# Six of 416 embedding gathers moved from GpSimd's indirect DMAs to row-by-row DMAs on SyncE

## The chip, the cores and the metric

The kernel runs on one core of a Trainium2 chip. A core has five engines that run side by side: PE (TensorE, matrix multiply), DVE (VectorE), ACT (ScalarE), POOL (GpSimd) and SP (SyncE, here only a queue of DMA issues), and 16 DMA engines that they share. Engines wait for each other by semaphores. The metric is the device time of one execution in microseconds, the median of some runs.

## What is computed

The reference is a recommendation model on a batch of 2048 with 26 sparse features. Each feature has a table of 12500 rows of 64 floats. Cut to what matters:

```python
x = dense_inputs                                  # (2048, 13)
for W, b, g, be in bot:                           # 13 -> 512 -> 256 -> 64
    x = _bn(relu(x @ W + b), g, be)               # batch norm over all 2048
embs = vmap(lambda tbl, idx: tbl[idx], ...)(emb_tables, sparse_inputs)   # (2048, 26, 64)
T = concatenate([embs, x[:, None, :]], axis=1)    # 27 vectors per sample
Z = einsum('bnd,bmd->bnm', T, T)
h = concatenate([x, Z[:, iu, ju]], axis=1)        # upper triangle: 351, and x: 64
for W, b, g, be in top:                           # 415 -> 512 -> 256 -> 1
    h = _bn(relu(h @ W + b), g, be)
return sigmoid(h)                                 # (2048, 1)
```

An index below zero counts from the end of the table and is clamped to it, as the reference's indexing does. The lookups are 2048 x 26 = 53,248 rows of 256 B.

## The kernel before

**Gathers.** The batch is cut into 16 parts of 128 samples (`PARTS`), each of two halves h of 64 samples (`UNIT`). One indirect DMA on POOL fetches 128 rows of 256 B, one to each partition: a column `col = 2 * k + h` of `stage` holds their row numbers, for a pair k of tables (13 pairs, `TP`). The lower 64 partitions get table 2k and the upper 64 table 2k + 1. A part takes 26 gathers, all parts 416. In parts 0 to 14 they come from a loop of 5 x 3 (line 320) into three slots of `emb`, with one semaphore for each four pairs. In the last part, number 15 (line 331), they come in another order: all pairs of half 0, then all of half 1, with a semaphore for each half and each of three groups of pairs (`LAST_GROUPS`: 0 to 7, 8 to 11, 12). Behind them on POOL stand only four subtractions of the top net (line 340).

**Row numbers.** DVE makes them from the raw indices (`make_rows`, lines 794 to 798: add 12500 to the negative ones, clamp) and adds the start of the table in `stage_part` (line 802), into one of three slots of `stage`. The first three parts are staged at once; in the loop part i + 3 is staged once part i has been transposed. POOL waits for that with `slot_open` (lines 315 and 325).

**A part in the loop.** PE transposes the gathered rows (line 441), DVE copies them to `TT` (line 853), PE multiplies each sample's 27 vectors by themselves into two `z_bank`s (line 455), DVE and ACT copy these to `Zs` (`take_z`, line 254), and PE runs layer 0 of the top net on it (lines 466 and 469). ACT applies bias and relu (lines 646 and 648), and DVE takes the statistics for the batch norm (line 864).

**The last part** does the same half by half, in an order written out by hand for PE: the transposes of half 0 (line 479), `last_z(0)` (line 493), the first group of transposes of half 1, two matmuls on idle data that keep the clock up (`keep_clock`, line 351), layer 0 of half 0 (lines 504 and 507, with a transpose back at line 516), the other two groups of half 1, `last_z(1)`, and layer 0 of half 1. Each step waits for its semaphores in that order:

```python
for g in range(len(LAST_GROUPS)):
    last_transposes(0, g)
keep_clock(7, z_bank[0])
last_z(0)
last_transposes(1, 0)
keep_clock(2, tr_bank[1])
pe.wait_ge(l0_relu, LAST * K0)
last_layer0_with_back(0)
last_transposes(1, 1)
last_transposes(1, 2)
```

Layer 0 of a half waits until DVE and ACT have copied all of that half's Z. After the last part come layers 1 and 2 of the top net, which need the statistics of all parts.

**SP** issues the twelve loads at the start (lines 288 to 300), then waits for `prob_ready` (line 301) and stores the output (line 302). The bottom net runs on PE, ACT and DVE at the start, while POOL gathers already.

Of the kernel before, what the change touches and what calls it, by code (L numbers as in the profile page):

```python
# [36 lines left out]
I32 = mybir.dt.int32  # L37
U32 = mybir.dt.uint32
ALU = mybir.AluOpType
ACT = mybir.ActivationFunctionType  # L40

P = 128
B = 2048
NF = 26
V = NF + 1
D = 64
VOCAB = 12500
# [8 lines left out]
UNIT = P // 2  # L56
# [3 lines left out]
LAST = PARTS - 1  # L60
LAST_SLOT = LAST % SLOTS
LAST_GROUPS = ((0, 8), (8, 12), (12, 13))
# [7 lines left out]
CHUNKS = B // CHUNK  # L70
CU = CHUNK // UNIT
PW = NF
FIRST_COLS = slice(0, SLOTS * PW)
LATER_COLS = slice(SLOTS * PW, PARTS * PW)

# [16 lines left out]
    return min(ZC, NF - ZC * q)  # L92


def rec_program(nc, idx, table, dense_t, params, identity, bw0, bw1, bw2, tw0x, twx, tw1, out):
    ctx = ExitStack()
    with ctx:
        def sb(name, shape, dt=F32):
            return ctx.enter_context(nc.sbuf_tensor(name, shape, dt))
# [4 lines left out]
        def sem(name):  # L104
            return ctx.enter_context(nc.semaphore(name))


        idx_raw = sb("idx_raw", [P, PARTS * PW], I32)
        idx_neg = sb("idx_neg", [P, PARTS * PW])
        idx_wrapped = sb("idx_wrapped", [P, PARTS * PW])  # L110

        idx_clamped = sb("idx_clamped", [P, (PARTS + SLOTS) * PW])
        table_base = sb("table_base", [P, PW], I32)
        stage = sb("stage", [P, SLOTS, PW], U32)
        emb = sb("emb", [P, SLOTS, TP, 2, D])

        emb_last = emb[:, LAST_SLOT, :, :, :].rearrange("p k h d -> p (k h d)").rearrange(
            "p (h k d) -> p h k d", h=2, k=TP)
# [64 lines left out]
        slot_open = sem("slot_open")  # L183
        part_started = sem("part_started")
        landed = [[sem("landed%d_%d" % (s, g)) for g in range(GROUPS)] for s in range(SLOTS)]
        landed_last = [[sem("landed_last%d_%d" % (h, g)) for g in range(len(LAST_GROUPS))] for h in range(2)]
        transposed = sem("transposed")
        tt_written = sem("tt_written")
# [68 lines left out]
        def last_blocks(g):  # L257

            k0, k1 = LAST_GROUPS[g]
            return [(k, min(k + 2, k1)) for k in range(k0, k1, 2)]  # L260
# [24 lines left out]
        @block.sync  # L285
        def _(sp):

            sp.dma_start(idx_raw[:, FIRST_COLS], idx[:, FIRST_COLS]).then_inc(first_idx_loaded, 16)
            sp.dma_start(idx_raw[:, LATER_COLS], idx[:, LATER_COLS]).then_inc(idx_loaded, 16)
            sp.dma_start(dense_sb[:, :], dense_t).then_inc(bottom_loaded, 16)  # L290
            sp.dma_start(bw0_sb[:, :], bw0).then_inc(bottom_loaded, 16)
            sp.dma_start(par[:, :], params).then_inc(bottom_loaded, 16)
            sp.dma_start(w1_sb["bot"][:, :, :], bw1.rearrange("(k p) n -> p k n", p=P)).then_inc(bw1_loaded, 16)
            for dup in range(2):
                sp.dma_start(bw2_sb[:, :, dup * D:(dup + 1) * D],
                             bw2.rearrange("(k p) n -> p k n", p=P)).then_inc(bw1_loaded, 16)
            sp.dma_start(ident[:, :], identity).then_inc(ident_loaded, 16)
            sp.dma_start(tw0_sb[:, :, :], tw0x).then_inc(top_loaded, 16)
            sp.dma_start(twx_sb[:, :], twx).then_inc(top_loaded, 16)
            sp.dma_start(w1_sb["top"][:, :, :], tw1.rearrange("(k p) n -> p k n", p=P)).then_inc(top_loaded, 16)  # L300
            sp.wait_ge(prob_ready, 1)
            sp.dma_start(out, prob[0:P:QUAD, :, :].rearrange("p a b -> p (a b)")).then_inc(stored, 16)
            sp.wait_ge(stored, 16)


        @block.gpsimd
        def _(pool):

            for e in range(2):
                pool.iota(table_base[e * UNIT:(e + 1) * UNIT, :], pattern=[[2 * VOCAB, TP], [0, 2]],  # L310
                          base=e * VOCAB, channel_multiplier=0).then_inc(base_ready, 1)
            with pool.Fori(0, LOOPS) as it:
                for s in range(SLOTS):

                    pool.wait_ge(slot_open, it * SLOTS + (s + 1))
                    pool.sem_inc(part_started, 1)
                    for k in range(TP):
                        for h in range(2):
                            col = 2 * k + h
                            pool.indirect_dma_start(  # L320
                                out=emb[:, s, k, h, :], out_offset=None, in_=table,
                                in_offset=bass.IndirectOffsetOnAxis(ap=stage[:, s, col:col + 1], axis=0),
                            ).then_inc(landed[s][k // GROUP], 16)

            pool.wait_ge(slot_open, PARTS)
            pool.sem_inc(part_started, 1)
            for h in range(2):
                for g, (k0, k1) in enumerate(LAST_GROUPS):
                    for k in range(k0, k1):
                        col = 2 * k + h  # L330
                        pool.indirect_dma_start(  # L331
                            out=emb_last[:, h, k, :], out_offset=None, in_=table,
                            in_offset=bass.IndirectOffsetOnAxis(ap=stage[:, LAST_SLOT, col:col + 1], axis=0),
                        ).then_inc(landed_last[h][g], 16)


            for n, o in enumerate((0, 2, 1, 3)):
                pool.wait_ge(last_hi, n + 1)
                part = slice(LAST * 2 * UNIT, B)
                pool.tensor_tensor(hidden0["lo"][:, o, part], h0_part[:, o, :], hidden0["hi"][:, o, part],  # L340
                                   ALU.subtract).then_inc(last_lo, 1)
# [3 lines left out]
        def _(pe):  # L345
# [128 lines left out]
            def last_transposes(h, g):  # L474


                pe.wait_ge(landed_last[h][g], (LAST_GROUPS[g][1] - LAST_GROUPS[g][0]) * 16)
                for c, (k, k_end) in enumerate(last_blocks(g)):
                    tr = nc.tensor.transpose(last_tr_bank[g][0:(k_end - k) * D, c * P:(c + 1) * P],  # L479
                                             emb_last[:, h, k:k_end, :].rearrange("p k d -> p (k d)"),  # L480
                                             ident[:, :])
                tr.then_inc(last_transposed, 1)

# [45 lines left out]
# [10 lines that stand above are left out]
            last_back(0, 1, pre0_v, last_relu_v)  # L539
# [166 lines left out]
        def _(dve):  # L706
            def chain(semaphore, count):

                done = [count]

                def step(ins):
                    done[0] += 1
                    ins.then_inc(semaphore, 1)
                    dve.wait_ge(semaphore, done[0])
                return step
# [75 lines left out]
            def make_rows(step, cols):  # L791


                step(nc.vector.tensor_scalar(idx_neg[:, cols], idx_raw[:, cols], 0.0, float(VOCAB),
                                             ALU.is_lt, ALU.mult))
                step(nc.vector.tensor_tensor(idx_wrapped[:, cols], idx_raw[:, cols], idx_neg[:, cols], ALU.add))
                step(nc.vector.tensor_scalar(idx_clamped[:, cols], idx_wrapped[:, cols], 0.0, float(VOCAB - 1),
                                             ALU.max, ALU.min))
# [7 lines left out]
            step = chain(idx_step, 0)  # L806
            make_rows(step, FIRST_COLS)
            dve.wait_ge(base_ready, 2)
# [4 lines left out]

            nc.vector.memset(Zs[:, :, :], 0.0).then_inc(cleared, 1)
            nc.vector.memset(idx_clamped[:, PARTS * PW:(PARTS + SLOTS) * PW], 0.0).then_inc(consts_ready, 1)
            nc.vector.memset(idle_operand[:, :], 0.0).then_inc(consts_ready, 1)
            nc.vector.memset(ones[:, :], 1.0).then_inc(consts_ready, 1)
            nc.vector.memset(eps_col[:, :], EPS).then_inc(consts_ready, 1)
# [177 lines left out]
```

## Time and profile before

| | |
|---|---|
| Median of 3 runs | 583.62 us (583.38 to 583.76) |
| Profiled execution | 583.09 us, its span 581.0 us |
| Mean granted TensorE clock | 0.762 |
| POOL busy | 396.2 us (68%), 426 instructions |
| PE busy | 368.5 us (63%) |
| DVE busy | 238.6 us (41%) |
| ACT busy | 190.0 us (33%) |

Times in the profile count from the span's start. "Idle before" is the time in which an engine stood still ahead of an instruction, and behind the arrow stands what ended it. The granted clock is a share of TensorE's full clock: 1.00 is 2.4 GHz and 0.50 is 1.2 GHz. DMA issues on SP are not counted as busy and appear as the queue SPq.

### The profile page before, as it was taken

The page shows a single profiled execution, that of the slowest core. Times are in us where ns is not written, and L with a number is a line of the kernel's source. Part 1 is how long each engine was busy: PE and PEld are TensorE (multiplying, and loading weights), DVE is VectorE, ACT ScalarE, POOL GpSimd, SP SyncE. Part 2 cuts the span into 40 slices and gives each one's busy share as a digit, 9 for nine tenths or more (in the row PEclk, how much of TensorE's full clock was granted, in tenths as well). Part 3 has the DMA queues.
Part 4 walks back from the last instruction along what each step waited for, and adds up shares of the span by engine and source line. Part 5 has one row for each costly group of instructions (what it writes and reads, how often), then busy time and mean ns, then how long its engine had stood idle before and what let it go on. Part 6 is the DMA issues. An engine that isn't in the chain of part 4 may idle for free.

```text
span 581.0 us, 13877 instructions
## 1 busy us (share of the span) xinstructions
PE 368.5 (63%) x5806; PEld 278.4 (48%) x5827; DVE 238.6 (41%) x640; ACT 190.0 (33%) x509; POOL 396.2 (68%) x426
## 2 busy tenths in 40 slices
PE   6959768678678282735637281735637281767895
PEld 2328437466477161533526171533535170656682
DVE  5772354644634242424223242424234142453622
ACT  4742145425325050413214050413213050454223
POOL 5777777777777777777777777777777777771100
PEclk9999888687587666685859576575859575788998
DMA  8212122222222122222122221212222221220000
GB/s 245 53 26 28 25 29 28 28 29 28 30 28 28 27 28 29 29 27 29 25 29 30 27 29 26 29 27 28 30 29 27 28 27 26 30 27 9 2 0 1
DMA packets 15895, 18.30 MB, mean 31 GB/s; under 512 B 7614, under 2 KB 8894, under 8 KB 15695
## 3 DMA queue, kind: packets, MB, share of 16 engines
q0 software_dynamic: 13312, 13.66, 18.2%
q1 hardware_dynamic: 2524, 3.72, 1.9%
q8 instruction: 53, 0.87, 0.6%
q14 instruction: 6, 0.05, 0.0%
HBM read 17.34 MB, written 0.01 MB: 30 GB/s over the span
## 4 chain that ended last, share of the span: by engine, by line
POOL 66%; issue 22%; PE 7%; DVE 2%; ACT 2%; DMA 1%; POOLq 0%; DVEq 0%; ACTq 0%
POOL emb L320 63%; POOL emb L331 3%; PE l_bank L393 3%; PE l_bank L399 1%; PE l_bank L507 1%; ACT Zs L280 1%; DMA emb<-table,stage 0%; DVE moments_top L743 0%; PE l_bank L554 0%; DMA idx_raw<-idx 0%; PE l_bank L504 0%; PE tr_bank L479 0%; ACT prob L699 0%; DVE stats_t L872 0%; ACT norm_top L588 0%
## 5 line engine op out<-in xcount | busy, mean ns | idle before, releaser
L320 POOL DMA_INDIRECT emb<-table,stage x390 | 369.3, 947 | 121.6 <-issue 118.5
L280 ACT ACTIVATE Zs<-z_bank 27x112 f32<-27x112 f32 (+3 forms) x272 | 92.3, 339 | 209.6 <-PE z_bank L455 203.9
L441 PE MATMUL tr_bank<-ident,emb 128*128 128x128 f32 x195 | 39.7, 331 | 138.6 <-DMA emb<-table,stage 115.2
L254 DVE COPY Zs<-z_bank 27x112 f32<-27x112 f32 (+3 forms) x272 | 88.8, 326 | 47.9 <-PE z_bank L455 42.8
L469 PE MATMUL l_bank<-Zs,tw_sb 128*128 128x128 f32 x840 | 106.2, 279 | 0.0
L469 PEld LDWEIGHTS l_bank<-Zs,tw_sb 128*128 128x128 f32 x840 | 101.9, 197 | 0.0
L853 DVE COPY TT<-tr_bank 128x512 f32<-128x512 f32 (+1 forms) x60 | 55.7, 972 | 108.4 <-PE tr_bank L441 108.0
L441 PEld LDWEIGHTS tr_bank<-ident,emb 128*128 128x128 f32 x195 | 25.7, 162 | 151.0 <-issue 104.7
L455 PE MATMUL z_bank<-TT 64*27 64x26 f32 x3840 | 59.9, 220 | 30.6 <-issue 19.3
L455 PEld LDWEIGHTS z_bank<-TT 64*27 64x27 f32 x3840 | 54.4, 137 | 38.4 <-issue 36.1
L864 DVE BATCH_NORM_STATS2 stats_t<-h_part 128x128 f32 x60 | 17.7, 295 | 111.3 <-ACT hidden_hi L648 111.3
L646 ACT ACTIVATE h_part<-l_bank,par 128x128 f32<-128x128 f32 x60 | 22.0, 367 | 92.2 <-PE l_bank L469 92.2
L351 PE MATMUL tr_bank<-idle_operand 128*128 128x512 bf16 x95 | 41.6, 605 | 5.4 <-issue 5.4
L393 PE MATMUL l_bank<-hidden_hi,w_hi 128*128 128x512 f32 x64 | 26.5, 415 | 7.5 <-DVE w_hi L767 7.5
L409 PE MATMUL l_bank<-hidden,bw_sb 13*128 13x512 f32 x32 | 27.7, 1061 | 5.4 <-DMA par<-params 5.4
L466 PE MATMUL l_bank<-x_all,twx_sb 128*128 x120 | 27.2, 311 | 5.6 <-ACT Zs L280 5.4
L331 POOL DMA_INDIRECT emb<-table,stage x26 | 24.6, 944 | 7.9 <-issue 7.9
L466 PEld LDWEIGHTS l_bank<-x_all,twx_sb 128*128 128x128 f32 x120 | 20.0, 210 | 17.7 <-issue 17.7
L393 PE MATMUL l_bank<-hidden_lo,w_hi 128*128 128x512 f32 x64 | 26.0, 406 | 0.0
L351 PEld LDWEIGHTS tr_bank<-idle_operand 128*128 128x128 bf16 x112 | 13.7, 136 | 22.1 <-issue 20.7
L648 ACT ACTIVATE hidden_hi<-l_bank,par 128x128 f32 x60 | 21.5, 359 | 0.0
L409 PEld LDWEIGHTS l_bank<-hidden,bw_sb 13*128 13x128 f32 x32 | 10.5, 330 | 21.0 <-issue 15.1
(120 smaller groups left out, 276.0 us busy)
## 6 DMA issues: line engine op xcount, KB each, us to landing
emb<-table,stage POOLq DMA_INDIRECT x416, 2.7
tw_sb<-tw0x SPq DMA_DIRECT2D x1, 1792.0 KB, 8.7
bw_sb<-bw SPq DMA_DIRECT2D x1, 512.0 KB
tw_sb<-tw SPq DMA_DIRECT2D x1, 512.0 KB, 11.5
twx_sb<-twx SPq DMA_DIRECT2D x1, 256.0 KB, 9.7
idx_raw<-idx SPq DMA_DIRECT2D x1, 169.0 KB, 2.8
bw_sb<-bw SPq DMA_DIRECT2D x2, 64.0 KB
hidden<-dense_t SPq DMA_DIRECT2D x1, 104.0 KB
```

The source lines that it names most:

```text
L254: last = copy(dst, src[:, :, ZC * q:ZC * q + w])
L280: return nc.scalar.activation(dst, src, ACT.Copy)
L320: pool.indirect_dma_start(out=emb[:, s, k, h, :], out_offset=None, in_=table, in_offset=bass.IndirectOffsetOnAxis(ap=stage[:, s, col:col + ...
L331: pool.indirect_dma_start(out=emb_last[:, h, k, :], out_offset=None, in_=table, in_offset=bass.IndirectOffsetOnAxis(ap=stage[:, LAST_SLOT, ...
L351: nc.tensor.matmul(bank[:, :], idle_operand[:, 0:P], idle_operand[:, :], start=True, stop=True)
L393: nc.tensor.matmul(bank, w1_scaled["hi"][:, k, o * P:(o + 1) * P], hidden0[part][:, k, ch * CHUNK:(ch + 1) * CHUNK], start=(n == 0 and par ...
L409: nc.tensor.matmul(bank, bw0_sb[:, o * P:(o + 1) * P], dense_sb[:, ch * CHUNK:(ch + 1) * CHUNK], start=True, stop=True).then_inc(mm_done[" ...
L441: tr = nc.tensor.transpose(tr_bank[g % 2][:, c * P:(c + 1) * P], emb[:, s, k, :, :].rearrange("p h d -> p (h d)"), ident[:, :])
L455: mm = nc.tensor.matmul(bank[QUAD * j:QUAD * j + V, x * ZM:(x + 1) * ZM], one, one[:, 1:V], start=True, stop=True)
L466: nc.tensor.matmul(acc, twx_sb[:, cols], x_all[:, bass.ds(i * (2 * UNIT), 2 * UNIT)], start=True, stop=False)
L469: mm = nc.tensor.matmul(acc, tw0_sb[:, c, cols], Zs[:, c, :], start=False, stop=(c == ZC - 1))
L853: nc.vector.tensor_copy(TT[:, 0, :, n0:n0 + w].rearrange("p b n -> p n b"), tr_bank[g % 2][:, 0:w * UNIT].rearrange("p (n b) -> p n b", n= ...
```

## The change

The gathers of half 0, pairs 0 to 5, of the last part leave POOL. Their 6 x 128 row numbers come as a small array of its own (`idx_sp`, one partition for a pair, one column for a destination row), which SP loads as its fourth DMA. DVE turns them into row numbers in four instructions, after those of the parts, with the table starts from a third iota on POOL. SP, after its loads, reads 16 row numbers at a time from SBUF into registers and issues one direct DMA of one row of 256 B for each, into a tensor of its own, `emb_sp`: 48 register loads and 768 DMAs. Each pair has one semaphore, which counts 128 x 16. PE's transposes of half 0, group 0 wait for these six semaphores and for the two gathers that POOL still issues for the group. POOL issues 390 + 20 = 410 gathers. SP's wait for `prob_ready` and the store of the output stand behind the row DMAs.

```diff
--- before.py
+++ after.py
@@ -70,6 +70,8 @@
 CHUNKS = B // CHUNK
 CU = CHUNK // UNIT
 PW = NF
+SP_PAIRS = 6
+SP_BATCH = 16
 FIRST_COLS = slice(0, SLOTS * PW)
 LATER_COLS = slice(SLOTS * PW, PARTS * PW)
 
@@ -92,7 +94,7 @@
     return min(ZC, NF - ZC * q)
 
 
-def rec_program(nc, idx, table, dense_t, params, identity, bw0, bw1, bw2, tw0x, twx, tw1, out):
+def rec_program(nc, idx, idx_sp, table, dense_t, params, identity, bw0, bw1, bw2, tw0x, twx, tw1, out):
     ctx = ExitStack()
     with ctx:
         def sb(name, shape, dt=F32):
@@ -112,6 +114,12 @@
         idx_clamped = sb("idx_clamped", [P, (PARTS + SLOTS) * PW])
         table_base = sb("table_base", [P, PW], I32)
         stage = sb("stage", [P, SLOTS, PW], U32)
+        sp_raw = sb("sp_raw", [SP_PAIRS, P], I32)
+        sp_neg = sb("sp_neg", [SP_PAIRS, P])
+        sp_clamped = sb("sp_clamped", [SP_PAIRS, P])
+        sp_base = sb("sp_base", [SP_PAIRS, P], I32)
+        sp_rows = sb("sp_rows", [SP_PAIRS, P], U32)
+        emb_sp = sb("emb_sp", [P, SP_PAIRS, D])
         emb = sb("emb", [P, SLOTS, TP, 2, D])
 
         emb_last = emb[:, LAST_SLOT, :, :, :].rearrange("p k h d -> p (k h d)").rearrange(
@@ -183,6 +191,11 @@
         slot_open = sem("slot_open")
         part_started = sem("part_started")
         landed = [[sem("landed%d_%d" % (s, g)) for g in range(GROUPS)] for s in range(SLOTS)]
+        sp_idx_loaded = sem("sp_idx_loaded")
+        sp_base_ready = sem("sp_base_ready")
+        sp_step = sem("sp_step")
+        sp_rows_ready = sem("sp_rows_ready")
+        landed_sp = [sem("landed_sp%d" % k) for k in range(SP_PAIRS)]
         landed_last = [[sem("landed_last%d_%d" % (h, g)) for g in range(len(LAST_GROUPS))] for h in range(2)]
         transposed = sem("transposed")
         tt_written = sem("tt_written")
@@ -288,6 +301,7 @@
             sp.dma_start(idx_raw[:, FIRST_COLS], idx[:, FIRST_COLS]).then_inc(first_idx_loaded, 16)
             sp.dma_start(idx_raw[:, LATER_COLS], idx[:, LATER_COLS]).then_inc(idx_loaded, 16)
             sp.dma_start(dense_sb[:, :], dense_t).then_inc(bottom_loaded, 16)
+            sp.dma_start(sp_raw[:, :], idx_sp).then_inc(sp_idx_loaded, 16)
             sp.dma_start(bw0_sb[:, :], bw0).then_inc(bottom_loaded, 16)
             sp.dma_start(par[:, :], params).then_inc(bottom_loaded, 16)
             sp.dma_start(w1_sb["bot"][:, :, :], bw1.rearrange("(k p) n -> p k n", p=P)).then_inc(bw1_loaded, 16)
@@ -298,6 +312,16 @@
             sp.dma_start(tw0_sb[:, :, :], tw0x).then_inc(top_loaded, 16)
             sp.dma_start(twx_sb[:, :], twx).then_inc(top_loaded, 16)
             sp.dma_start(w1_sb["top"][:, :, :], tw1.rearrange("(k p) n -> p k n", p=P)).then_inc(top_loaded, 16)
+
+            regs = [sp.alloc_register("sp_row%d" % r) for r in range(SP_BATCH)]
+            sp.wait_ge(sp_rows_ready, 1)
+            for k in range(SP_PAIRS):
+                for p0 in range(0, P, SP_BATCH):
+                    sp.load(regs, sp_rows[k:k + 1, p0:p0 + SP_BATCH])
+                    for p, reg in enumerate(regs, p0):
+                        row = sp.snap(reg, min_val=0, max_val=NF * VOCAB - 1)
+                        sp.dma_start(emb_sp[p:p + 1, k, :], table[bass.ds(row, 1), :]).then_inc(landed_sp[k], 16)
+
             sp.wait_ge(prob_ready, 1)
             sp.dma_start(out, prob[0:P:QUAD, :, :].rearrange("p a b -> p (a b)")).then_inc(stored, 16)
             sp.wait_ge(stored, 16)
@@ -309,6 +333,8 @@
             for e in range(2):
                 pool.iota(table_base[e * UNIT:(e + 1) * UNIT, :], pattern=[[2 * VOCAB, TP], [0, 2]],
                           base=e * VOCAB, channel_multiplier=0).then_inc(base_ready, 1)
+            pool.iota(sp_base[:, :], pattern=[[VOCAB, 2], [0, UNIT]], base=0,
+                      channel_multiplier=2 * VOCAB).then_inc(sp_base_ready, 1)
             with pool.Fori(0, LOOPS) as it:
                 for s in range(SLOTS):
 
@@ -327,6 +353,8 @@
             for h in range(2):
                 for g, (k0, k1) in enumerate(LAST_GROUPS):
                     for k in range(k0, k1):
+                        if h == 0 and k < SP_PAIRS:
+                            continue
                         col = 2 * k + h
                         pool.indirect_dma_start(
                             out=emb_last[:, h, k, :], out_offset=None, in_=table,
@@ -474,10 +502,16 @@
             def last_transposes(h, g):
 
 
-                pe.wait_ge(landed_last[h][g], (LAST_GROUPS[g][1] - LAST_GROUPS[g][0]) * 16)
+                k0, k1 = LAST_GROUPS[g]
+                by_sp = max(0, min(SP_PAIRS, k1) - k0) if h == 0 else 0
+                for k in range(k0, k0 + by_sp):
+                    pe.wait_ge(landed_sp[k], P * 16)
+                if k1 - k0 > by_sp:
+                    pe.wait_ge(landed_last[h][g], (k1 - k0 - by_sp) * 16)
                 for c, (k, k_end) in enumerate(last_blocks(g)):
+                    source = emb_sp if h == 0 and k < SP_PAIRS else emb_last[:, h, :, :]
                     tr = nc.tensor.transpose(last_tr_bank[g][0:(k_end - k) * D, c * P:(c + 1) * P],
-                                             emb_last[:, h, k:k_end, :].rearrange("p k d -> p (k d)"),
+                                             source[:, k:k_end, :].rearrange("p k d -> p (k d)"),
                                              ident[:, :])
                 tr.then_inc(last_transposed, 1)
 
@@ -813,6 +847,13 @@
 
             nc.vector.memset(Zs[:, :, :], 0.0).then_inc(cleared, 1)
             nc.vector.memset(idx_clamped[:, PARTS * PW:(PARTS + SLOTS) * PW], 0.0).then_inc(consts_ready, 1)
+            dve.wait_ge(sp_idx_loaded, 16)
+            step = chain(sp_step, 0)
+            step(nc.vector.tensor_scalar(sp_neg[:, :], sp_raw[:, :], 0.0, float(VOCAB), ALU.is_lt, ALU.mult))
+            step(nc.vector.tensor_tensor(sp_neg[:, :], sp_raw[:, :], sp_neg[:, :], ALU.add))
+            step(nc.vector.tensor_scalar(sp_clamped[:, :], sp_neg[:, :], 0.0, float(VOCAB - 1), ALU.max, ALU.min))
+            dve.wait_ge(sp_base_ready, 1)
+            nc.vector.tensor_tensor(sp_rows[:, :], sp_clamped[:, :], sp_base[:, :], ALU.add).then_inc(sp_rows_ready, 1)
             nc.vector.memset(idle_operand[:, :], 0.0).then_inc(consts_ready, 1)
             nc.vector.memset(ones[:, :], 1.0).then_inc(consts_ready, 1)
             nc.vector.memset(eps_col[:, :], EPS).then_inc(consts_ready, 1)
@@ -978,8 +1019,11 @@
         q, c = divmod(m - 1, ZC)
         tw0x[QUAD * q + n, c] = w0[D + row]
 
+    idx_sp = idx[:, LAST * PW:LAST * PW + 2 * SP_PAIRS].reshape(P, SP_PAIRS, 2)[:, :, 0].T
+
     arrays = {
         "idx": np.ascontiguousarray(idx),
+        "idx_sp": np.ascontiguousarray(idx_sp),
         "table": get("L0_rec_emb_tables").reshape(NF * VOCAB, D),
         "dense_t": np.ascontiguousarray(dense_t),
         "params": params,
```

## Rows read from the trace of the kernel before

**Rows 1.** Page, chain of waits: shares of the span by engine

```profile
POOL 66%; issue 22%; PE 7%; DVE 2%; ACT 2%; DMA 1%; POOLq 0%; DVEq 0%; ACTq 0%
```

**Rows 2.** Page, costliest groups: busy us, mean ns, idle before and releaser

```profile
L320 POOL DMA_INDIRECT emb<-table,stage x390 | 369.3, 947 | 121.6 <-issue 118.5
...
L331 POOL DMA_INDIRECT emb<-table,stage x26 | 24.6, 944 | 7.9 <-issue 7.9
```

**Rows 3.** Timeline of POOL: start us, us, instruction, idle before

```profile
4.36 1.12 POOL L320 DMA_INDIRECT emb<-table,stage  x1 [3.10 <-DVE stage L802]
...
492.52 0.94 POOL L331 DMA_INDIRECT emb<-table,stage  x1 [0.30 <-issue]
...
517.50 0.94 POOL L331 DMA_INDIRECT emb<-table,stage  x1 [0.30 <-issue]
...
523.74 0.95 POOL L331 DMA_INDIRECT emb<-table,stage  x1 [0.30 <-issue]
```

**Rows 4.** Timeline of PE and ACT in the last part, 511 to 538 us

```profile
511.18 0.82 PE L479 MATMUL tr_bank<-ident,emb 128*128 128x128 f32 x6
...
514.63 1.71 PE L493 MATMUL z_bank<-TT 64*27 64x26 f32 x128 [1.01 <-DVE TT L267]
...
515.83 4.27 ACT L280 ACTIVATE Zs<-z_bank 27x56 f32<-27x56 f32 x16 [1.76 <-PE z_bank L493]
...
520.25 1.11 PE L479 MATMUL tr_bank<-ident,emb 128*128 128x128 f32 x4 [3.91 <-DMA emb<-table,stage]
...
522.15 0.70 PE L504 MATMUL l_bank<-twx_sb,x_all 128*64 128x128 f32 x4
...
526.90 0.33 PE L516 MATMUL l_bank<-ident,pre 128*128 128x128 f32 x1
...
528.19 0.44 PE L479 MATMUL tr_bank<-ident,emb 128*128 128x128 f32 x2
...
530.40 4.26 ACT L280 ACTIVATE Zs<-z_bank 27x56 f32<-27x56 f32 x16 [1.08 <-PE z_bank L493]
...
534.81 0.44 PE L504 MATMUL l_bank<-twx_sb,x_all 128*64 128x128 f32 x4 [2.71 <-ACT Zs L280]
...
537.58 0.33 PE L516 MATMUL l_bank<-ident,pre 128*128 128x128 f32 x1
```

**Rows 5.** Gathers of line 320, from issue to landing

```profile
DMA to landing us min/median/max: 2.3/2.7/3.5
```

**Rows 6.** Stretches: length, busy us of each engine, granted clock, DMA share, GB/s

```profile
516.40:519.40 3.00, 0.00 (x0) 0.00 (x0) 2.83 (x12) 2.85 (x13) 2.39 (x3) 1.00 0.22 28
519.40:520.00 0.60, 0.00 (x0) 0.00 (x0) 0.50 (x3) 0.58 (x3) 0.29 (x2) 0.52 0.13 24
...
532.10:534.80 2.70, 0.00 (x0) 0.02 (x1) 2.26 (x10) 2.45 (x10) 0.00 (x0) 1.00 0.00 0
```

**Rows 7.** Timeline of SP's queue: DMA issues

```profile
0.74 0.39 SPq L288 DMA_DIRECT2D idx_raw<-idx  x1
...
2.14 0.31 SPq L291 DMA_DIRECT2D bw_sb<-bw  x1
...
5.89 0.43 SPq L300 DMA_DIRECT2D tw_sb<-tw  x1
578.83 0.61 SPq L302 DMA_DIRECT2D out<-prob  x1
```

**Rows 8.** Register work: ns min/median/max, first and last start us

```profile
L466 PEldq FUSED_REGOPS  x15: 46/46/51, 93.5 to 503.8; - x15
...
L315 POOLq ALU_OP  x10: 32/32/45, 21.7 to 444.8; - x10
...
L802 DVEq FUSED_REGOPS  x15: 69/69/69, 83.9 to 494.6; - x15
```

**Rows 9.** Timeline of DVE: its first statistics of the bottom net

```profile
10.21 0.70 DVE L827 BATCH_NORM_STATS2 stats_b<-z_bank 128x6 f32<-128x512 f32 x1 [3.21 <-ACT z_bank L614]
```

## The prediction

> **What bounds the kernel now.** I read the chain of waits first. It puts 66% of the span on POOL and 22% on "issue" [rows 1], and the groups say what that is: 390 gathers at line 320 of 947 ns each, 118.5 us of "issue" gaps between them (0.30 us each), and 26 more at line 331 [rows 2]. Only one gather of the 390 waits for anything else, 3.1 us at the start (121.6 us of idle less 118.5) [rows 2]. From 4.36 us (line 320) to 492.52 us (line 331) 390 gathers start, one each (492.52 - 4.36) / 390 = 1.252 us; inside the last part the step is (523.74 - 492.52) / 25 = 1.249 us [rows 3]. Up to there the kernel runs at POOL's cadence.
>
> The change does not touch the cadence, only the last part, so the timeline of that stretch decides what a removed gather is worth. PE is still busy with part 14 until 511.18, and only then transposes half 0 of the last part [rows 4]. The last gather of that half is the 13th, started at 492.52 + 12 x 1.249 = 507.5 and landed 2.7 us later (the median to landing [rows 5]) at 510.2. So half 0 is released by PE, not by POOL. The first group of half 1 (pairs 0 to 7) does wait for POOL: PE stands idle 3.91 us before 520.25, which is the landing of the 21st gather, started at 517.50 [rows 3, 4]. After that PE works on without waiting for a gather: the transposes at 528.19 need the 26th, started at 523.74 and landed at about 526.4 to 526.5 [rows 3 to 5]. POOL and the PE chain are thus joined at one point of the tail, with little behind it.
>
> **POOL's six gathers.** They take 6 x 1.249 = 7.5 us off POOL. The 21st gather becomes the 15th, started at 492.52 + 14 x 1.249 = 510.0, landed at 512.7. The last becomes the 20th, started at 516.25, landed at 519.0. Neither is then late for PE.
>
> **What is late next.** The four transposes of half 1 no longer wait and can follow the Z matmuls of half 0, which end at 514.63 + 1.71 = 516.34 [rows 4]. Then come two clock-keeping matmuls, until about 517.8. Layer 0 of half 0 (line 504) cannot start: it waits for the copies out of Z, and ACT's end at 515.83 + 4.27 = 520.10 [rows 4]. They do not depend on the gathers removed. In half 1, where this is already the limit, layer 0 starts 0.15 us after the copies: 530.40 + 4.26 = 534.66 by the same copies, 534.81 [rows 4]. So it starts at 520.25 in place of 522.15: **1.9 us gained** of POOL's 7.5.
>
> **The clock.** From 519.40 on the granted clock is 0.52, the lower of the two levels (1.2 GHz), after PE had issued nothing since 516.34; in the gap at 532.1, 2.7 us long and after a burst of matmuls, it stays 1.00 (2.4 GHz) [rows 6]. In the change the gap is 517.8 to 520.25, 2.45 us, again after matmuls. I take it as like the second. The price comes from the same work at both levels: from the start of line 504 to line 516, half 0 takes 526.90 - 522.15 = 4.75 us and half 1 537.58 - 534.81 = 2.77 us [rows 4]. That is **2.0 us more**. The transposes at 528.19 move to about 524.3, still later than the last gather's landing at 519.0. Everything behind keeps its lengths. Sum: 583.09 (the profiled execution, span 581.0) - 1.9 - 2.0 = 579.2. The median of the runs is 583.62, 0.53 above the profiled one: 579.7.
>
> **SP's rows.** 6 x 128 = 768 direct DMAs of 256 B and 48 register loads stand on SP, in order, and all must have landed when PE reaches half 0 at 511.2. SP is free: its issues end at 6.3 us and the store comes at 578.83 [rows 7]. It starts at about 8 us (one more issue, and four small DVE steps of about 0.2 us each). The budget per row is (511.2 - 2.7 - 8) / 768 = **0.652 us**, its share of a load included.
> The trace shows no such DMA and no load, so bounds. An issue on SP takes 0.31 us at the least and 0.61 us at the most; from 0.74 to 5.89 there are 11, 0.468 us apart [rows 7]. I take 0.468, the mean; the tiny store is the nearest in size, but it is the first after a long wait. Work on registers ahead of an instruction takes 32 to 69 ns [rows 8]; I take 46. A load of 16 registers costs at the least an ALU step, 0.03 us, at the most a DMA's trip, 2.7 us [rows 5, 8]; I take the middle, 1.4 us, 0.09 a row. Centre: 768 x (0.468 + 0.046) + 48 x 1.4 = 395 + 67 = 462 us, done at 470, landed at 473: 38 us in hand. Low end 768 x 0.31 + 8 = 246, in time. High end 768 x (0.61 + 0.10) + 48 x 2.7 + 8 = 683, 175 us late, since nothing hides it.
> On the load the Trainium skill speaks against the change. "DMA: Bandwidth & Descriptors", section "Latency and other measured facts", gives a floor of about 600 ns a load, and "Runtime: NRT & Kernel Launch", section "Instruction fetch mechanics", about 200 ns for each register even in bulk, for loads from HBM. By the first the sum is 29 us lighter and by the second 154 us in place of 67, SP done at 557; no row here shows either.
>
> **The small edits.** One issue ahead of the bottom layer's inputs delays PE and ACT by about 0.5 us at the start, and four DVE steps by about 0.8 us; DVE's first statistics wait 3.21 us [rows 9]. What could reach POOL is the staging of part 3, ready at 83.9 [rows 8] and wanted at 4.36 + 78 x 1.252 = 102: 18 us of cover. The third iota (0.2 us) lies in POOL's 3.1 us wait. Extra DMA traffic: POOL's cadence is the same 1.25 us in the first 20 us, beside SP's bulk loads, so I price it at nothing; if it lengthened landings to the 3.5 us seen at most [rows 5], part 14 would end 0.8 us later. A gain from any of these has no place to arise.
>
> **The rivals.**
> A, SP is late. Mechanism: the row fetches, not POOL or PE, release half 0. With 0.468 + 0.069 + 2.7 / 16 = 0.706 us a row, SP ends at 550, data at 553, 42 us after 511.2. PE waits that long at the low level and repeats its transposes and Z matmuls there (up to 2 us): 579.7 + 42 + 2 = **623**. It decides against the change from 2 to 4 us of lateness, 0.655 us a row, only 9% above my centre of 0.60. For it: the store's 0.61 us; against: the 0.31 us of a DMA with 13 rows. The skill's 200 ns a register, above, is this case.
> B, the clock falls in the shorter gap too: only the 1.9 us, **581.7**. For it: the gap is just 0.25 us shorter than the one that kept it.
> C, the gain is eaten: gathers land or issue a little slower beside 768 more DMAs. One per cent of the cadence before the last part is 390 x 0.0125 = 4.9 us. Result within 0.2% of **583.6**. Against: the cadence in the first 20 us.
> D, the tail follows POOL one for one, 7.5 us, **576.1**. Against: PE reaches half 0 at 511.18 whatever POOL does, and the copies end at 520.10.
>
> **How the numbers follow.** Forecast 0.36, B 0.16, A 0.34, C 0.09, D 0.05. Predicted 579.7, with its own range 578.5 to 582. A difference under 0.2% (1.2 us) can't be told from none. Faster: forecast, B and D, 0.57; same: C, 0.09; slower: A, 0.34. The range of 578 to 640 leaves out D below and, of A, what costs over 0.728 us a row, some 0.14.
>
> **What would show it.** Right: SP's last row DMA starts before 505; no wait of PE for emb_sp; POOL's last gather at 516.2; the transposes of half 1 follow the Z matmuls at once; line 504 starts at 520.2 with a granted clock of 1.00 until 526. Wrong: PE idle before the first transposes of half 0 with a DMA as releaser (A); clock at 0.5 after 519.4 (B); a cadence over 1.252 us or PE's part 14 ending after 511.2 (C).

## The result and the profile after

The changed kernel takes 581.40 us, the median of 20 runs (580.15 to 583.88), against 583.43 us for the kernel before (582.12 to 584.38, 20 runs). The ratio is 0.9971, with an interval of 0.9961 to 0.9980: faster by 2.0 us (1.2 to 2.3 by the interval), where 3.9 were forecast. The profiled execution took 581.71 us, its span 579.9.

The page of the changed kernel, the chain of waits by engine and the two groups of gathers, against [rows 1, 2]:

```profile
POOL 63%; issue 22%; PE 9%; ACT 3%; DVE 2%; DMA 1%; POOLq 0%; DVEq 0%; ACTq 0%
...
L346 POOL DMA_INDIRECT emb<-table,stage x390 | 368.8, 946 | 121.5 <-issue 118.6
...
L359 POOL DMA_INDIRECT emb<-table,stage x20 | 19.0, 950 | 6.1 <-issue 6.1
```

The 390 gathers of parts 0 to 14 have kept their 946 ns and their gaps, and 20 are left of 26. What PE, ACT and POOL do in the last part stands in the timeline (start us, duration us), against [rows 3, 4]:

```profile
492.23 0.94 POOL L359 DMA_INDIRECT emb<-table,stage  x1 [0.30 <-issue]
...
510.99 0.49 PE L513 MATMUL tr_bank<-ident,emb_sp 128*128 128x128 f32 x3
...
515.66 4.27 ACT L293 ACTIVATE Zs<-z_bank 27x56 f32<-27x56 f32 x16 [1.78 <-PE z_bank L527]
...
516.07 0.94 POOL L359 DMA_INDIRECT emb<-table,stage  x1 [0.30 <-issue]
...
516.36 1.11 PE L513 MATMUL tr_bank<-ident,emb 128*128 128x128 f32 x4
...
520.07 0.69 PE L538 MATMUL l_bank<-twx_sb,x_all 128*64 128x128 f32 x4 [1.74 <-ACT Zs L293]
...
524.18 0.33 PE L550 MATMUL l_bank<-ident,pre 128*128 128x128 f32 x1
...
532.09 0.44 PE L538 MATMUL l_bank<-twx_sb,x_all 128*64 128x128 f32 x4 [2.71 <-ACT Zs L293]
...
536.48 0.33 PE L550 MATMUL l_bank<-ident,pre 128*128 128x128 f32 x1
```

Read it against the forecast. PE takes the rows of `emb_sp` at 510.99 with no wait. POOL's last gather starts at 516.07 (516.2 forecast). The transposes of half 1 follow the Z matmuls at once, at 516.36. Layer 0 of half 0 starts at 520.07, after ACT's copies (519.93), in place of 522.15. All that came as said. What did not come is the clock: from line 538 to line 550, half 0 takes 524.18 - 520.07 = 4.11 us (2.77 forecast) and half 1 takes 536.48 - 532.09 = 4.39 us, where it took 2.77 in the profile of before.

Stretches of the same execution; the third column from the right is the granted clock:

```profile
511.00:516.40 5.40, 4.20 (x145) 2.77 (x143) 3.12 (x8) 3.38 (x9) 4.18 (x5) 0.97 0.19 29
516.40:518.30 1.90, 1.90 (x7) 0.95 (x6) 1.77 (x9) 1.80 (x8) 0.61 (x1) 0.50 0.24 32
...
530.00:532.00 2.00, 0.00 (x0) 0.00 (x0) 1.68 (x8) 1.86 (x8) 0.00 (x0) 1.00 0.00 0
532.00:534.00 2.00, 1.91 (x28) 1.95 (x30) 0.00 (x0) 0.00 (x0) 0.00 (x0) 0.78 0.00 0
534.00:536.00 2.00, 2.00 (x22) 2.00 (x21) 0.00 (x0) 0.28 (x1) 0.00 (x0) 0.50 0.00 0
```

The granted clock is at its lower level, 1.2 GHz, already at 516.4, while PE works and ahead of the pause that I had weighed. Ahead of half 1 it is 1.00 over the whole pause, and it falls again inside layer 0 of half 1.

SP's queue: the register loads, the moves of a register and the row DMAs (ns min/median/max, first and last start), and SP's one long wait:

```profile
L320 SPq TENSOR_LOAD <-sp_rows x48: 1135/1228/1365, 7.4 to 387.5; - x48
...
L323 SPq MOVE emb_sp<-table x768: 29/29/37, 8.7 to 395.2; - x192
L323 SPq DMA_DIRECT2D emb_sp<-table x768: 224/225/437, 8.7 to 395.2; - x192
...
SPq L326 <- ACT prob L733: 182.2, 1, 182.2
```

A row costs (395.2 - 8.7) / 767 = 0.504 us, and SP then idles for 182 us.

### The profile page after: what moved, and what is told of

The parts are those of the page before. It is cut to its first block, busy times and chain, and to the rows that moved or that the text cites. A ratio compares the mean times of both kernels' runs of the same rounds, so it can differ in the third digit from the quotient of the medians.

```text
span 579.9 us, 16256 instructions
## 1 busy us (share of the span) xinstructions
PE 375.5 (65%) x5827; PEld 278.8 (48%) x5827; DVE 239.7 (41%) x644; ACT 190.3 (33%) x509; POOL 390.4 (67%) x421
## 3 DMA queue, kind: packets, MB, share of 16 engines
q1 hardware_dynamic: 4072, 3.92, 2.2%
## 4 chain that ended last, share of the span: by engine, by line
POOL 63%; issue 22%; PE 9%; ACT 3%; DVE 2%; DMA 1%; POOLq 0%; DVEq 0%; ACTq 0%
POOL emb L346 63%; PE l_bank L421 3%; ACT Zs L293 2%; PE l_bank L541 1%; PE l_bank L427 1%; PE l_bank L497 1%; PE z_bank L483 1%; DMA emb<-table,stage 0%; DVE moments_top L777 0%; DVE TT L282 0%; PE l_bank L588 0%; PE z_bank L527 0%; DMA idx_raw<-idx 0%; PE l_bank L538 0%; ACT prob L733 0%
## 5 line engine op out<-in xcount | busy, mean ns | idle before, releaser
L346 POOL DMA_INDIRECT emb<-table,stage x390 | 368.8, 946 | 121.5 <-issue 118.6
L497 PE MATMUL l_bank<-Zs,tw_sb 128*128 128x128 f32 x840 | 104.4, 276 | 0.0
L497 PEld LDWEIGHTS l_bank<-Zs,tw_sb 128*128 128x128 f32 x840 | 100.0, 194 | 0.0
L483 PE MATMUL z_bank<-TT 64*27 64x26 f32 x3840 | 63.1, 219 | 29.4 <-issue 17.3
L379 PE MATMUL tr_bank<-idle_operand 128*128 128x512 bf16 x112 | 47.5, 595 | 0.0
L359 POOL DMA_INDIRECT emb<-table,stage x20 | 19.0, 950 | 6.1 <-issue 6.1
```

Source lines behind the costliest of these rows:

```text
L346: pool.indirect_dma_start(out=emb[:, s, k, h, :], out_offset=None, in_=table, in_offset=bass.IndirectOffsetOnAxis(ap=stage[:, s, col:col + ...
L379: nc.tensor.matmul(bank[:, :], idle_operand[:, 0:P], idle_operand[:, :], start=True, stop=True)
L483: mm = nc.tensor.matmul(bank[QUAD * j:QUAD * j + V, x * ZM:(x + 1) * ZM], one, one[:, 1:V], start=True, stop=True)
L497: mm = nc.tensor.matmul(acc, tw0_sb[:, c, cols], Zs[:, c, :], start=False, stop=(c == ZC - 1))
```

## The experiments

All are timed beside the kernel before on the same chip (583.3 to 583.6 us there). Each profile is one execution and can lie over or under its kernel's median: POOL's arrival at the last part alone differs by up to 0.9 us between them. So the "tail" below is taken from PE's first transposes of half 0 to the end of the span: 581.0 - 511.18 = 69.8 us before, 579.9 - 510.99 = 68.9 in the change.

**e4, the row DMAs alone.** POOL gathers all 416 columns again and PE reads those. Nobody uses the rows that SP fetches. Cut to what matters; the run also lets SP wait for its rows before it stores the output:

```diff
 # POOL, last part
-                        if h == 0 and k < SP_PAIRS:
-                            continue
 # PE, last_transposes
-                by_sp = max(0, min(SP_PAIRS, k1) - k0) if h == 0 else 0
+                by_sp = 0
-                    source = emb_sp if h == 0 and k < SP_PAIRS else emb_last[:, h, :, :]
+                    source = emb_last[:, h, :, :]
```

> SP fetches the 768 rows as in the change, but POOL issues all 416 gathers again and PE transposes those; the rows of SP are used by nobody, SP waits for them before the store. The cost of the row DMAs alone. Theory: SP ends at 395 us and POOL's cadence stays 1.249 us, so 583.4 within 0.5. Rival 'toll' (the missing 2 us are the price of 768 more DMAs beside POOL's): 585 or more.

Measured 583.58 us, ratio 1.0001 (0.9992 to 1.0010). So 768 row DMAs, 48 loads and the small DVE and POOL work cost nothing that can be told from zero (at most 0.6 us by the interval), and the toll of rival C, 4.9 us for each per cent of cadence, is not there. This run is also a second look at the kernel before, with POOL issuing everything. Its timeline:

```profile
520.04 1.11 PE L513 MATMUL tr_bank<-ident,emb 128*128 128x128 f32 x4 [3.83 <-DMA emb<-table,stage]
...
521.94 0.70 PE L538 MATMUL l_bank<-twx_sb,x_all 128*64 128x128 f32 x4
...
525.87 0.33 PE L550 MATMUL l_bank<-ident,pre 128*128 128x128 f32 x1
...
533.77 0.44 PE L538 MATMUL l_bank<-twx_sb,x_all 128*64 128x128 f32 x4 [2.71 <-ACT Zs L293]
...
538.21 0.33 PE L550 MATMUL l_bank<-ident,pre 128*128 128x128 f32 x1
```

The wait for the 21st gather is back, 3.83 us, but half 1 takes 538.21 - 533.77 = 4.44 us. So the 2.77 us in the profile of before are not what half 1 always takes. Tail 70.7 us: against this one the change gains 1.8.

**e3, two pairs in place of six.**

```diff
-SP_PAIRS = 6
+SP_PAIRS = 2
```

> The change with SP fetching two pairs in place of six: POOL issues 414. Theory 'one joint': the 21st gather becomes the 19th and lands 2.5 us earlier, at about 517.7; transposes and two idle matmuls are done by about 520, when the copies of Z end. So two gathers give what six give: 581.4 (580.9 to 581.9). Rival 'each gather counts' (the gain of six is 2.0, so 0.33 each): 582.8. Rival '1.25 us each, less a toll of the row DMAs': with two the toll is a third, 583.4 - 2.5 + 1.8 = 582.7.

Measured 581.60 us, 0.9968 (0.9956 to 0.9980): the whole gain of six. Its timeline of PE:

```profile
518.03 1.11 PE L513 MATMUL tr_bank<-ident,emb 128*128 128x128 f32 x4 [2.18 <-DMA emb<-table,stage]
519.37 0.63 PE L379 MATMUL tr_bank<-idle_operand 128*128 128x512 bf16 x1 [0.22 <-issue]
519.93 0.70 PE L538 MATMUL l_bank<-twx_sb,x_all 128*64 128x128 f32 x4
```

PE still waits 2.18 us for the gather, and yet line 538 starts 519.93 - 510.68 = 9.25 us after the first transposes of half 0, against 520.07 - 510.99 = 9.08 with six pairs. The last four of the six gathers bought 0.2 us, since ACT's copies, which end at 519.61 here, are then nearly as late as what the gather holds back.

**e1, e2, e9, e10, e8: the clock.** Idle matmuls added to the last part of the change (e1), of the kernel before (e2), of one half of the change (e9, e10), or taken out (e8):

```diff
 # e1: all three;  e9: the first two;  e10: the third
-            keep_clock(7, z_bank[0])
+            keep_clock(11, z_bank[0])
-            keep_clock(2, tr_bank[1])
+            keep_clock(9, tr_bank[1])
-            keep_clock(5, tr_bank[1])
+            keep_clock(14, tr_bank[1])
 # e2, in the kernel before: 7 -> 11, 5 -> 14, and
             last_z(0)
+            keep_clock(15, tr_bank[1])
             last_transposes(1, 0)
 # e8: the three calls (7, 2, 5) removed
```

> The changed kernel with PE's three idle stretches of the last part filled with idle matmuls (7 to 11, 2 to 9, 5 to 14 of them). Theory 'clock': the change gained about 2.0 us in place of 3.9 because PE stayed at the low level over layer 0 of both halves; with PE busy, line 541 of both halves runs at 1.73 us for 28 matmuls, and the time falls by 1.5 to 3 us against the change, to about 578.5 to 580. Rival 'the tail has another limit' (copies of Z, DVE, the extra DMAs): 581.4, nothing gained. Rival 'the idle matmuls get in the way at the low level' (9 x 0.43 = 3.8 us in place of the 2.7 us gap): 582 or more.

> The kernel before, POOL issuing all 416 gathers, with its three idle stretches filled in the same way (11 idle matmuls, 15 ahead of the transposes of half 1, 14). Theory 'clock': the wait of 3.9 us for the 21st gather stays, but layer 0 of half 0 runs at the high level, 2.0 us less: about 581.5. Together with e1 it says whether the clock and the gathers add up: e1 should be 1.9 us under this one. Rival 'the clock is worth nothing': 583.4. Rival 'idle matmuls in the way': 584.

> The change with more idle matmuls only ahead of layer 0 of half 0 (7 to 11 and 2 to 9; the 5 of half 1 stay). Theory 'clock': e1 gained 2.1 us over the change from both halves. Line 541's 28 matmuls take 2.86 us in half 0 of the change against 1.73 at the high level, with its line 538 about 1.3 to 1.5 us in all; half 1 about 1.6 us where it is low. If half 1 stays as it is, 579.9 to 580.3. Rival 'the low stretch only moves' (what half 0 gains half 1 loses): 581.4.

> The change with more idle matmuls only ahead of layer 0 of half 1 (5 to 14). Theory 'clock': half 1 runs high, 1.0 to 1.6 us less in the executions where it ran low: 580.2 to 580.8. Rival 'half 1 is usually high, as in the profile of the kernel before': 581.4, nothing gained.

> The change without the 7, 2 and 5 idle matmuls of the last part (the other end of e1's scale). Theory 'clock': PE falls to the low level already for the Z matmuls and transposes of half 0, and layer 0 of both halves runs low throughout: 582 to 584. Rival 'the low level comes anyway and these matmuls do nothing': 581.4.

The table has e3 to e6 beside them (e5 and e6 are told below). Its last two columns go by one profiled execution each, whose own time stands in the fourth:

| | median us | ratio, interval | profiled us | line 538 to 550, half 0 / half 1 | tail us |
|---|---|---|---|---|---|
| before (lines 504 to 516) | 583.43 | | 583.09 | 4.75 / 2.77 | 69.8 |
| e4, as before | 583.58 | 1.0001 (0.9992 to 1.0010) | 583.56 | 3.93 / 4.44 | 70.7 |
| the change | 581.40 | 0.9971 (0.9961 to 0.9980) | 581.71 | 4.11 / 4.39 | 68.9 |
| e3, two pairs | 581.60 | 0.9968 (0.9956 to 0.9980) | 581.92 | 4.32 / 4.21 | 69.2 |
| e5, part 14 (lines 550 to 562) | 575.35 | 0.9860 (0.9845 to 0.9875) | 576.68 | 4.02 / 4.44 | 70.6 |
| e6, eight pairs | 596.69 | 1.0230 (1.0214 to 1.0245) | 595.90 | 2.77 / 2.77 | 66.8 |
| e8, no idle matmuls | 583.26 | 0.9994 (0.9984 to 1.0005) | 582.91 | 4.69 / 5.20 | 70.3 |
| e9, half 0 filled | 581.12 | 0.9965 (0.9951 to 0.9979) | 581.12 | 2.77 / 4.44 | 67.4 |
| e10, half 1 filled | 579.96 | 0.9946 (0.9932 to 0.9959) | 581.57 | 5.32 / 2.77 | 68.8 |
| e1, both filled | 579.30 | 0.9931 (0.9918 to 0.9945) | 579.30 | 2.78 / 2.77 | 65.8 |
| e2, before, both filled | 580.23 | 0.9948 (0.9935 to 0.9962) | 580.06 | 2.77 / 2.77 | 67.5 |

Timeline of PE in e1:

```profile
517.61 1.89 PE L379 MATMUL tr_bank<-idle_operand 128*128 128x512 bf16 x8
520.60 0.44 PE L538 MATMUL l_bank<-twx_sb,x_all 128*64 128x128 f32 x4 [1.11 <-ACT Zs L293]
...
523.38 0.33 PE L550 MATMUL l_bank<-ident,pre 128*128 128x128 f32 x1
...
531.29 0.44 PE L538 MATMUL l_bank<-twx_sb,x_all 128*64 128x128 f32 x4 [0.79 <-ACT Zs L293]
...
534.06 0.33 PE L550 MATMUL l_bank<-ident,pre 128*128 128x128 f32 x1
```

With its pauses filled the change comes to 579.3 us, near the 579.7 that I forecast for it unfilled, and both halves run at 2.77 us. e8 is the other end of the scale: without the 7, 2 and 5 idle matmuls the change loses its whole gain (583.26 us), and both halves run low (4.69 and 5.20 us), as the theory expected.

The two halves do not come apart as cleanly. In each profile the filled half runs at 2.77 us and the other still low (4.44 in e9, 5.32 in e10). By the medians e10 gains 1.4 us over the change, and e9 only 0.3, which cannot be told from none and is what the rival "the low stretch only moves" said. e9's profile speaks against that rival (its tail is 1.5 us shorter than the change's, with half 1 as there; its PE reached half 0 0.8 us later, 0.5 of which is POOL's later arrival, 492.75 against 492.23). e10's profile speaks for it in part: half 0 takes 1.2 us more than in the change, but that execution took 1.6 us more than e10's median. So what filling one half alone is worth stays open; what filling both is worth, 2.1 us, does not.

e2 fell further than expected, 3.3 us in place of 2.0. That fits e4's profile, where both halves of the kernel before run low and not one (8.37 us together, 2.83 more than two halves at 2.77); that this is the usual execution is inferred from the medians. Between e2 and e1, with the clock at its high level in both, the gathers are worth 67.5 - 65.8 = 1.7 us of tail; the medians differ by 0.9, with overlapping intervals. Only 1.3 of the 1.7 lie ahead of layer 0 of half 0 (520.89 - 510.72 = 10.17 in e2, 520.60 - 511.69 = 8.91 in e1). The rest is behind it: in e2 PE has become fast enough to wait for the 26th gather as well, as its timeline shows:

```profile
526.05 0.30 PE L479 MATMUL z_bank<-ident,emb 128*64 128x128 f32 x1 [0.67 <-DMA emb<-table,stage]
```

**e5, six gathers taken from part 14 instead.** POOL's and PE's last loop pass is written out, `emb_sp` has room for both halves, and the six pairs' row numbers come from part 14's columns. Cut to POOL's loop; `gathers` holds its old body, and leaves out half 0 of the first `by_sp` pairs:

```diff
+            with pool.Fori(0, LOOPS - 1) as it:
+                for s in range(SLOTS):
+                    gathers(it, s, 0)
+            for s in range(SLOTS):
+                gathers(LOOPS - 1, s, SP_PAIRS if s == SLOTS - 1 else 0)
```

> SP fetches six gathers as in the change, but those of part 14 (half 0, pairs 0 to 5) in place of the last part's. The last loop pass is written out on POOL and PE, and POOL issues 26 in the last part again. Theory 'place': PE's tail starts from the landing of part 14's last gather, so all of it moves 6 x 1.249 = 7.5 us earlier, the wait for the 21st gather of the last part with it (it stays 3.9 us): about 576.0. Rival 'a gather is worth 0.33 us, wherever it is taken': 581.4. Rival 'part 13 is next': PE must end part 13 before, at 478.6, still 8 us ahead of the new landing, so nothing held back.

Measured 575.35 us, 0.9860 (0.9845 to 0.9875): 8.3 us gained by as many gathers, four times the change's gain. Timeline of PE in the kernel before, where part 14's last gather is what PE waits for, and then in e5:

```profile
494.10 0.47 PE L441 MATMUL tr_bank<-ident,emb 128*128 128x128 f32 x1 [1.44 <-DMA emb<-table,stage]
```

```profile
487.20 0.47 PE L476 MATMUL tr_bank<-ident,emb 128*128 128x128 f32 x1 [2.07 <-DMA emb<-table,stage]
...
504.25 0.82 PE L525 MATMUL tr_bank<-ident,emb 128*128 128x128 f32 x6
...
513.11 1.12 PE L525 MATMUL tr_bank<-ident,emb 128*128 128x128 f32 x4 [3.50 <-DMA emb<-table,stage]
```

Half 0 starts at 504.25, 6.9 us before the kernel before (511.18), as the landing of part 14's last gather does (487.20 against 494.10), and the wait for the last part's 21st gather is there again, 3.50 us. The medians gain 0.8 us more than the 7.5 of six steps of POOL. No run settles that: none has the loop pass written out and no gather moved, so a share of the 8.3 us can be due to the written-out pass.

**e6, eight pairs.** `SP_PAIRS = 8`.

> The change with eight pairs on SP. At 0.504 us a row SP ends at 8.7 + 1024 x 0.504 = 525, the rows have landed at 527 to 528, 16 us after PE is ready for them. Theory 'SP late': 581.4 + 16 + up to 2 = 597 to 600, and PE waits at line 513 for emb_sp. Rival 'SP goes faster or its order doesn't matter': 581.4.

Measured 596.69 us, 1.0230 (1.0214 to 1.0245). Timeline of PE, and SP's DMAs:

```profile
527.01 1.09 PE L513 MATMUL tr_bank<-ident,emb_sp 128*128 128x128 f32 x4 [15.43 <-DMA emb_sp<-table]
...
536.93 0.44 PE L538 MATMUL l_bank<-twx_sb,x_all 128*64 128x128 f32 x4 [2.88 <-ACT Zs L293]
...
539.70 0.33 PE L550 MATMUL l_bank<-ident,pre 128*128 128x128 f32 x1
...
547.61 0.44 PE L538 MATMUL l_bank<-twx_sb,x_all 128*64 128x128 f32 x4 [2.72 <-ACT Zs L293]
...
550.38 0.33 PE L550 MATMUL l_bank<-ident,pre 128*128 128x128 f32 x1
```

```profile
L323 SPq DMA_DIRECT2D emb_sp<-table x1024: 224/225/600, 8.8 to 525.6; - x171
```

This is rival A, made to happen: rows at 0.505 us each, the last issued at 525.6, PE's 15.43 us wait for them, and 15.3 us over the change by the medians. In the profile half 0 starts 16.0 us later than in the change, and the tail is 2.1 us shorter, since both halves run at 2.77 us here. No pause was filled beyond what the change has, and the pauses ahead of the halves, 2.88 and 2.72 us, are no shorter than the change's 1.74 and 2.71, behind which both halves ran low. The median lies just under the 597 to 600 expected.

**e7, both findings together.** e5's edit with `SP_PAIRS = 7`, and e2's idle matmuls.

> Both findings together: seven gathers of part 14 on SP (896 rows, done at about 460 us), and the idle matmuls of e2 in the last part. Theory: 580.2 (e2) less 7 x 1.249 = 8.7 makes 571.5. If part 14 has a second limit (PE's part 13, or the rows of SP for its second group, wanted at 481), 573 or more. If the clock gives nothing here, 574.8.

Measured 572.40 us, 0.9813 (0.9799 to 0.9827): 11.2 us faster than the kernel before and 9.0 faster than the change, 0.9 short of the sum. Both halves run at 2.77 us there. The open point of e5 holds for it too.

## Why the prediction was wrong, point by point

**Right: which wait decides, and what is late next.** PE reached half 0 on its own account, the transposes moved to 516.4, and ACT's copies became the limit, worth 1.9 us by the profiles: from the first transposes of half 0 to layer 0 it is 522.15 - 511.18 = 10.97 us before, 10.98 in e4, and 9.08 in the change (forecast 1.9). The medians of the change and the kernel before differ by 2.0, so next to nothing is left for any other term. e3 and e5 show it from two sides: fewer gathers off the last part give the same, and as many off part 14 give 8.3 us. Rival D (7.5 us here) was rightly set aside.

**Right: SP in time, though two prices were off.** The row came to 0.504 us where I took 0.60, and SP's last row DMA starts at 395.2 where I had 470. The DMA itself is 225 ns where the loads of [rows 7] take 310 to 430, a move 29 ns, and the load 1.23 us against my 1.4. That sums to 225 + 29 + 1228 / 16 = 331 ns, and 173 ns a row stand in no row of the profile. My price for both together was 0.468, the step of the loads from start to start. The high end of my sum took 0.10 us for the register work, where [rows 8] show 0.069 at the most; the bound is looser by that, and nothing hangs on it.

On the load, the Trainium skill's "DMA: Bandwidth & Descriptors", section "Latency and other measured facts", gives a floor of about 600 ns, and the 1135 ns at the least are above it. The prediction's "29 us lighter" is a slip: by an estimate from that page's floor the 48 loads are 29 us in all, and the sum 38 us lighter. The Trainium skill's "Runtime: NRT & Kernel Launch", section "Instruction fetch mechanics", gives about 200 ns a register for loads from HBM; from SBUF the trace shows 1228 / 16 = 77 ns.

The budget of rows times step against PE's arrival held: no wait with 768 rows, and with a third more e6's rows landed 15.4 us late (16 expected).

**Right: no toll.** e4 is 1.0001.

**Wrong: the clock term, "2.0 us more".** This is the step that failed. It took the low level in half 0 and the high level in half 1 from one profiled execution, called the difference a property of the pauses (3.9 us of pause falls, 2.45 us keeps), and credited the change with bringing half 0 up, at half 1's level unchanged. The runs show instead that both halves run low both with POOL issuing all gathers (e4: 3.93 and 4.44) and in the change (4.11 and 4.39), so the sum, 8.37 against 8.50 us, did not change, and the term is about zero: of the 2.0 us between the medians the gathers account for 1.9, as the profiles price them. That the clock was what was missing is shown by e1: with PE kept busy both halves run at 2.77 us, and the time is the one forecast.

The rule of the pauses does not hold either. In the change the level had fallen by 516.4, ahead of the pause that was to decide. The pause of 2.7 us ahead of half 1 is alike in [rows 6], the change, e3, e4, e5, e6 and e9. The clock is still 1.00 as it ends, in all of them. In the first and in e6 the level then held through half 1, in the other five it fell within layer 0. And e6's half 0 kept the high level behind 2.88 us of pause. What decides when the level falls, these runs do not show; they show that it did not fall where more idle matmuls had filled the pauses, nor in layer 0 behind them (e1, e2, e7, and the filled halves of e9 and e10, all 2.77 or 2.78 us). I had the high half 1 as one row and no second.

Rival B, "the clock falls in the shorter gap too", at 581.7, has the time that came, and I gave it less than half the forecast's chance on the strength of a pause only 0.25 us shorter than the one row. Its mechanism is only half of what happened: half 0 ran low, but from a fall ahead of the gap, and half 1 ran low too, in the change as in e4, which B does not have.

## What to carry to other kernels

Taking work off the engine with the longest chain pays at the place where another engine waits for it: here six gathers gave 2.0 us in the last part, where two gave the same, and 8.3 us in the part before it, whose last landing starts PE's tail. A clock level read in one execution's pause is a sample and no rule: price it both ways, and if it is worth microseconds, try to fill the pauses with idle matmuls, which gave 2.1 us on the change (e1) and 3.3 us on the kernel before (e2). SP fetched rows by registers beside POOL without a cost that shows (e4), but the count it can do in the time it has is a hard edge, since behind it every row costs its full 0.5 us (e6).

## What the hardware showed beyond this

- A direct DMA of one row of 256 B takes 225 ns to issue on SP, against 310 to 430 ns for the loads of [rows 7], and two packets: the queue's packets went from 2524 to 4072, and 1548 / 768 = 2.02.
- POOL's cadence did not change beside such DMAs: the 390 gathers take 946 ns and their gaps as before, and in e6, where the rows still run beside the last part, its 18 gathers start (513.47 - 492.25) / 17 = 1.248 us apart (1.249 before).
- The granted clock fell to 0.50 by 516.4 us in the change, with PE busy for 4.20 of the 5.40 us before; before, it fell at 519.4, 3.0 us after PE's last matmul [rows 6]. The same code met the fall at different places.
